# A graph kernel whose gather issuer waits for a later landing before each group

## The chip, the core and the metric

The kernel runs on one core of one Trainium2 chip. A core has TensorE (PE in the profile) for matrix products, VectorE (DVE) and ScalarE (ACT) for elementwise work, GpSimd (POOL), which here issues the indirect gathers, and SyncE (SP), which issues DMAs and passes on semaphores. The metric is the device time of one launch in microseconds (us); lower is better.

## The reference

Two graph networks run one after the other on one graph with 6250 nodes and 100000 edges, sorted by destination. Everything is float32.

```
x = layernorm(x + L0(x)); x = layernorm(x + L1(x))
L0: three times  h = elu(layernorm(conv(h) * sigmoid(a)) ), then a last conv
    conv(h) = segment_sum((h @ W)[src] * norm, dst) + b       widths 128, 256, 256, 128
L1: twice        q, k, v = projections of layernorm(x) with position and degree terms
    att = sum over 16 of q[dst] * k[src], 8 heads, softmax over the edges of a node
    x = x + (segment_sum(v[src] * alpha, dst) @ Wo); x = x + feed_forward(x)
```

For each edge a row of the source node has to be fetched by its index, in each of the six passes (four convolutions, two attention layers).

## The kernel before

The six passes run in order. Each writes its node rows into a table in HBM (`tables[p]`, 128 float32 a row in passes 0 and 3, 256 in passes 1, 2, 4 and 5), and then fetches the rows of the edges' sources from it. Edges are cut into columns of 128 edges, and four columns (GC = 4) make a group, 512 edges. A gather is one indirect DMA on GpSimd (L1449): 128 rows, one for each partition, into one slot of `ring`. The ring has 28 slots, which is RG = 7 groups, one lap. A convolution pass gathers 112 groups (its first ten node tiles are summed from a dense count matrix `adjacency` instead), an attention pass 196: 840 groups and 3360 gathers in all.

On the consumer side, SyncE waits for the four landings of a group (L1355, or L1388 in attention) and counts `group_landed` up (L1356, L1389). TensorE then sums a convolution's group by matmuls of ring slots with one-hot masks (L1969; VectorE makes the masks at L807); in attention VectorE multiplies queries with the landed keys (L1024) and values with the softmax weights (L1044), and TensorE adds the messages (L1873). When a group has been used, VectorE (L864, L874) or ScalarE (L1584) counts `groups_freed` up.

On the producer side, `gather_lap` issues one lap. Before each group q it waits for `groups_freed` (L1446): the slots must be free. For q > 0 it first waits at L1444 for the landing semaphore of one of the four gathers of the group before. Each ring slot j has its own semaphore `landed[j]`, which counts 16 for each landing. The group before q has the slots q\*4-4 to q\*4-1. The kernel before waits for slot q\*4-3, the second of the four. No such wait stands ahead of q = 0, so 6 of 7 groups have it: 720 of the 840. At q = 3 the indices of the next lap are copied (L1434).

SyncE's own waits, the buffers, the order on all engines and the bytes moved are the same in both kernels.

Of the kernel before, what the change touches and what calls it, by code (L numbers as in the profile page):

```python
# [16 lines left out]
GC = 4  # L17
# [39 lines left out]
def build_gnn(nc, w, out):  # L57
# [84 lines left out]
    with ExitStack() as ctx:  # L142
# [6 lines left out]
        def sem(name):  # L149
            return ctx.enter_context(nc.semaphore(name))  # L150
# [197 lines left out]
        landed = [sem(f"landed_{j}") for j in range(RING)]  # L348
# [1049 lines left out]
        def _(pool):  # L1398
# [33 lines left out]
            def stage(half, col):  # L1432

                pool.tensor_copy(idx_stage[:, half, :], src_idx[:, bass.ds(col, RING)]).then_inc(idx_staged, 1)  # L1434

            def gather_lap(p, lap, half, staged, ahead_col):

                for q in range(RG):
                    if q == 0:
                        pool.wait_ge(idx_staged, staged + 1)  # L1440
                        pool.sem_inc(staging_seen, 1)

                    if q > 0:
                        pool.wait_ge(landed[q * GC - 3], lap * 16 + 16)  # L1444
                        pool.sem_inc(slots_seen, 1)
                    pool.wait_ge(groups_freed, lap * RG + q + 1)  # L1446
                    pool.sem_inc(slots_seen, 1)
                    for j in range(q * GC, (q + 1) * GC):
                        pool.indirect_dma_start(  # L1449
                            ring[:, j, 0:WIDTH[p]], None, tables[p][:, :],  # L1450
                            bass.IndirectOffsetOnAxis(ap=idx_stage[:, half, j:j + 1], axis=0),
                        ).then_inc(landed[j], 16)
                    if q == RG // 2:


                        pool.wait_ge(group_landed, lap * RG + 1)
                        pool.sem_inc(staging_seen, 1)
                        stage(1 - half, ahead_col)
# [6 lines left out]
            for p in range(CONVS):  # L1465


                pool.wait_ge(rows_written, 16 * stores_before(p))
                if p > 0:
                    pool.sem_inc(groups_freed, 2)  # L1470
                    pool.wait_ge(idx_staged, p * (2 * laps + 1))
                    pool.sem_inc(staging_seen, 1)
                stage(0, lap_col(0))
                with pool.Fori(0, laps) as two:
                    for half in range(2):
                        lap = two * 2 + half
                        gather_lap(p, p * 2 * laps + lap, half, p * (2 * laps + 1) + lap, lap_col(lap + 1))
            for p in range(CONVS, PASSES):


                pool.wait_ge(rows_written, 16 * stores_before(p))
                if p == CONVS:
                    pool.sem_inc(groups_freed, 2)
                before = CONVS * (2 * laps + 1) + (p - CONVS) * (LAPS * sweeps + 1)
                pool.wait_ge(idx_staged, before)
                pool.sem_inc(staging_seen, 1)
                stage(0, 0)
                with pool.Fori(0, sweeps) as s:
                    with pool.Fori(0, LAPS // 2) as two:
                        for half in range(2):  # L1490
                            lap = two * 2 + half
                            gather_lap(p, CONVS * 2 * laps + ((p - CONVS) * sweeps + s) * LAPS + lap, half,
                                       before + s * LAPS + lap, (lap + 1) * RING)
# [729 lines left out]
```

## Time and profile before

| what | value |
|---|---|
| median of 3 runs | 6456.78 us (6453.93 to 6461.71) |
| profiled execution, its own time | 6453.93 us |
| its span, first to last instruction | 6452.1 us |
| PE busy | 4547.5 us (70%) |
| DVE busy | 3845.7 us (60%) |
| POOL busy | 3405.0 us (53%) |
| mean granted TensorE clock | 0.847 |

The span and the execution's time are 1.8 us apart. No engine is busy all the time; the work is a ring of producers and consumers, and the chain of waits tells which of them ended last at each place. A POOL busy time counts the gathers' issue alone, about 0.95 us each; waiting isn't in it.

### The profile page before, as it was taken

Reading aid. Unit: us, or ns where it says so; the run is one execution under the profiler, and the core shown is the slowest. Engines: PE = TensorE matmul, PEld = TensorE weight load, DVE = VectorE, ACT = ScalarE, POOL = GpSimd, SP = SyncE. Lnnn points to the kernel's source line nnn. Section 1 sums busy time; section 2 is a strip of 40 time slices with the busy share of each in tenths; the row PEclk is TensorE's granted clock in tenths of the full one; section 3 lists DMA queues with packets and bytes.
Section 4 is the critical chain, followed back from the end, with each engine's and each line's share of the span. In section 5 each row is a group of like instructions: output and inputs, shape, how many; then the busy total and the mean of one; then the engine's idle time right before and its main releaser. Section 6 shows DMA issues by size and latency. Waiting matters only on the chain.

```text
span 6452.1 us, 115362 instructions
## 1 busy us (share of the span) xinstructions
PE 4547.5 (70%) x24609; PEld 3555.7 (55%) x24740; DVE 3845.7 (60%) x10619; ACT 677.2 (10%) x1598; POOL 3405.0 (53%) x3512
## 2 busy tenths in 40 slices
PE   2577766677889799987677666666677666665665
PEld 1121155566777677775566445555566545555565
DVE  8644447774444534444355566776677667766676
ACT  0001100000000000000011100111122200111111
POOL 0000067764765557654777577765444377765552
PEclk9995678777999999998789798888888888887787
DMA  1001143323444344433333244443333244543332
GB/s 52 20 40 61 79 140 101 106 87 100 144 135 137 108 149 139 131 114 118 98 109 121 73 138 138 143 124 111 102 104 101 85 137 137 142 118 105 104 107 59
DMA packets 308327, 696.19 MB, mean 108 GB/s; under 512 B 68879, under 2 KB 118156, under 8 KB 306822
## 3 DMA queue, kind: packets, MB, share of 16 engines
q0 software_dynamic: 146944, 381.90, 21.1%
q10 hardware_dynamic: 94620, 196.31, 8.9%
q1 hardware_dynamic: 66538, 115.35, 5.9%
q8 instruction: 97, 1.59, 0.1%
q14 instruction: 128, 1.05, 0.1%
HBM read 625.45 MB, written 67.83 MB: 107 GB/s over the span
## 4 chain that ended last, share of the span: by engine, by line
PE 35%; DVE 21%; issue 18%; POOL 12%; DVEq 7%; DMA 7%; POOLq 0%; SPq 0%; ACT 0%; ACTq 0%
POOL ring L1449 11%; PE acc_ps L1969 8%; DMA ring<-rows,idx_stage 6%; PE bank L1949 4%; PE acc_ps L1873 4%; PE q_ps L1864 2%; PE bank L2011 2%; DVE even_rows L601 2%; DVE wide L1024 2%; DVE dots L1027 2%; PE bank L1934 2%; DVE msg L1044 1%; PE bank L2123 1%; PE bank L2151 1%; PE acc_ps L1834 1%
## 5 line engine op out<-in xcount | busy, mean ns | idle before, releaser
L1449 POOL DMA_INDIRECT ring<-rows,idx_stage x3360 | 3360.5, 1000 | 1883.6 <-issue 949.8
L1969 PE MATMUL acc_ps<-ring,masks 128*128 x4800 | 1010.3, 360 | 344.0 <-DVE masks L807 169.8
L807 DVE SCALAR_TENSOR_TENSOR masks<-dst_f,neg_first,lane 128x256 f32<-128x256 f32 x1200 | 545.3, 484 | 1045.6 <-PE acc_ps L1969 897.4
L1969 PEld LDWEIGHTS acc_ps<-ring,masks 128*128 128x128 f32 x4800 | 822.8, 214 | 482.2 <-issue 419.3
L1873 PE MATMUL acc_ps<-msg,masks 128*128 x3904 | 689.3, 330 | 466.0 <-DVE msg L1044 465.6
L1873 PEld LDWEIGHTS acc_ps<-msg,masks 128*128 128x128 f32 x3904 | 606.8, 229 | 560.8 <-issue 556.5
L1864 PE MATMUL q_ps<-odd_rows,conv_only 128*128 (+1 forms) x3904 | 621.1, 314 | 402.6 <-DVE conv_only L814 395.0
L1864 PEld LDWEIGHTS q_ps<-odd_rows,conv_only 128*128 128x128 f32 x3904 | 553.7, 221 | 453.5 <-issue 444.9
L1434 POOL COPY idx_stage<-src_idx 128x28 int32 (+1 forms) x126 | 38.4, 305 | 1072.3 <-DVE bias_part L746 808.7
L814 DVE TENSOR_SCALAR conv_only<-conv_only,node_id 128x512 f32 x488 | 236.4, 497 | 344.9 <-PE q_ps L1864 215.3
L835 DVE SCALAR_TENSOR_TENSOR masks<-dst_f,neg_first,lane 128x512 f32<-128x512 f32 x488 | 366.6, 751 | 106.2 <-PE acc_ps L1873 84.1
L1024 DVE TENSOR_TENSOR wide<-q_ps,ring 128x512 f32 x392 | 270.6, 690 | 188.2 <-SPq L1389 155.1
L729 DVE TENSOR_SCALAR ring<-ring 128x784 f16 x434 | 184.1, 424 | 316.2 <-PE q_ps L1835 117.3
L1027 DVE TENSOR_REDUCE dots<-wide 128x32 f32<-128x512 f32 x392 | 269.0, 686 | 13.4
L1044 DVE TENSOR_TENSOR msg<-ring,msg x392 | 268.9, 686 | 1.2 <-ACT msg L1577 0.6
L1577 ACT ACTIVATE msg<-logits x392 | 89.1, 227 | 1625.2 <-DVE logits L1035 1598.7
L601 DVE TENSOR_TENSOR even_rows<-lane_bf,even_rows 128x1024 bf16<-128x1024 bf16 x196 | 239.0, 1220 | 29.3 <-PE bank L1800 19.5
L1800 PE MATMUL bank<-even_rows 128*128 128x49 bf16 x1568 | 90.6, 208 | 228.5 <-DVE even_rows L603 228.2
L2011 PE MATMUL bank<-conv_only,wide 128*128 128x256 f32 x490 | 177.0, 484 | 87.9 <-DVE rows L998 87.9
L1800 PEld LDWEIGHTS bank<-even_rows 128*128 128x128 bf16 x1568 | 68.9, 111 | 252.8 <-DVE even_rows L603 251.9
L1745 ACT ACTIVATE wide<-q_ps 128x512 f32<-128x512 f32 (+2 forms) x75 | 38.9, 519 | 1574.8 <-PE q_ps L1849 1568.2
L1845 PE MATMUL q_ps<-bias_rows,zeros_bf 128*128 128x512 bf16 x520 | 139.4, 392 | 45.3 <-DVE wide L1024 35.0
(304 smaller groups left out, 6186.0 us busy)
## 6 DMA issues: line engine op xcount, KB each, us to landing
conv_only<-dst_rows SPq DMA_DIRECT2D x396, 256.0 KB, 3.3
ring<-rows,idx_stage POOLq DMA_INDIRECT x3360, 3.0
adjacency<-odd_rows ACTq DMA_DIRECT2D x10, 3136.0 KB, 8.9
conv_only<-adjacency ACTq DMA_DIRECT2D x70, 384.0 KB, 3.9
msg<-adjacency ACTq DMA_DIRECT2D x60, 384.0 KB
wide<-adjacency ACTq DMA_DIRECT2D x60, 384.0 KB
turn_b<-adjacency ACTq DMA_DIRECT2D x60, 384.0 KB
part<-adjacency ACTq DMA_DIRECT2D x30, 448.0 KB, 4.0
```

Source lines behind the costliest of these rows:

```text
L601: vec.tensor_tensor(one_lo[:, j0:j1, :], lane_bf[:, :].unsqueeze(1).broadcast_to([P, k, P]), lo_f[:, e, bass.ds(b * HC + j0, k)].unsqueeze ...
L807: return vec.scalar_tensor_tensor(out=to, in0=dst_f[:, bass.ds(col + 2 * h, 2)].unsqueeze(2).broadcast_to([P, 2, P]), scalar=neg_first[:, ...
L835: vec.scalar_tensor_tensor(out=to, in0=dst_f[:, bass.ds(col, GC)].unsqueeze(2).broadcast_to([P, GC, P]), scalar=neg_first[:, bass.ds(t, 1) ...
L1024: vec.tensor_tensor(qk[:, :, :], q_ps[:, k, :].rearrange("p a (c f) -> p (a c) f", f=D), ring[:, bass.ds(slot, GC), 0:D], ALU.mult).then_i ...
L1027: vec.tensor_reduce(dots[:, :, :], qk[:, :, :].rearrange("p c (h d) -> p c h d", h=H), AX_X, ALU.add).then_inc(edge_step, 1)
L1044: vec.tensor_tensor(msg[:, k, :, 0:D].rearrange("p a c (h d) -> p (a c) h d", h=H), ring[:, bass.ds(slot, GC), D:KV].rearrange("p c (h d) ...
L1449: pool.indirect_dma_start(ring[:, j, 0:WIDTH[p]], None, tables[p][:, :], bass.IndirectOffsetOnAxis(ap=idx_stage[:, half, j:j + 1], axis=0) ...
L1864: ins = pe.matmul(to, mask_t[:, u, j, :], q_rows[:, bass.ds(t + u, 1), :].rearrange("p a f -> p (a f)"), start=u == 0, stop=u == nxt)
L1873: ins = pe.matmul(acc(t, 0, MSG), masks[:, 1 if shared else 0, j, :], msg[:, bass.ds(g & 1, 1), j, :].rearrange("p a m -> p (a m)"), start ...
L1949: ins = pe.matmul(to, parts(p)[q % PART_RING][:, r * P:(r + 1) * P], rows_in[p][:, m, 0:WIDTH[p]], start=False, stop=m == TILES - 1)
L1969: ins = pe.matmul(to, masks[:, u, j, :], rhs, start=False, stop=final and j == GC - 1)
L2011: pe.matmul(to, pair_t[:, i * K + k, :], conv_w[p][:, k, :], start=k == 0, stop=False)
```

## The change

The wait ahead of a group moves on by one gather: the issuer of group q now waits for the third gather of the group before, not for the second. Nothing else differs.

```
                     if q > 0:
-                        pool.wait_ge(landed[q * GC - 3], lap * 16 + 16)
+                        pool.wait_ge(landed[q * GC - 2], lap * 16 + 16)
                         pool.sem_inc(slots_seen, 1)
                     pool.wait_ge(groups_freed, lap * RG + q + 1)
                     pool.sem_inc(slots_seen, 1)
```

No row of any engine moves; only the semaphore that stands behind a wait is another. On GpSimd, at the start of a lap in a pass (`landed_1` is the second slot, `landed_5` the sixth), the kernel before has:

```order
L1449 DMA ring<-rows,idx_stage 128x128 x3
L1444 ISA
L1446 REGISTER_ALU [waits landed_1]
L1449 DMA ring<-rows,idx_stage 128x128 [waits groups_freed]
L1449 DMA ring<-rows,idx_stage 128x128 x3
L1446 REGISTER_ALU [waits landed_5]
```

and in the same place on GpSimd the changed kernel has:

```order
L1449 DMA ring<-rows,idx_stage 128x128 x3
L1444 ISA
L1446 REGISTER_ALU [waits landed_2]
L1449 DMA ring<-rows,idx_stage 128x128 [waits groups_freed]
L1449 DMA ring<-rows,idx_stage 128x128 x3
L1446 REGISTER_ALU [waits landed_6]
```

The four gathers of a group stand as one row with the wait for free slots and one of x3; the wait ahead of them names the slot one further on.

## Rows read from the trace of the kernel before

**Rows 1.** The page: the span, and the chain that ended last.

```profile
span 6452.1 us, 115362 instructions
...
PE 35%; DVE 21%; issue 18%; POOL 12%; DVEq 7%; DMA 7%; POOLq 0%; SPq 0%; ACT 0%; ACTq 0%
POOL ring L1449 11%; PE acc_ps L1969 8%; DMA ring<-rows,idx_stage 6%; PE bank L1949 4%; PE acc_ps L1873 4%; PE q_ps L1864 2%; PE bank L2011 2%; DVE even_rows L601 2%; DVE wide L1024 2%; DVE dots L1027 2%; PE bank L1934 2%; DVE msg L1044 1%; PE bank L2123 1%; PE bank L2151 1%; PE acc_ps L1834 1%
```

**Rows 2.** Who waited for whom, whole span: us, times, longest.

```profile
POOL ring L1449 <- ACTq L1584: 496.3, 139, 9.7
...
POOL ring L1449 <- DMA ring<-rows,idx_stage: 198.0, 162, 4.6
...
PE acc_ps L1969 <- SPq L1356: 168.4, 79, 5.6
...
POOL ring L1449 <- DVEq L874: 164.4, 45, 18.6
DVE wide L1024 <- SPq L1389: 155.1, 105, 3.8
...
POOL ring L1449 <- DVEq L864: 71.7, 29, 4.8
...
PE q_ps L1934 <- DMA conv_only<-adjacency: 10.6, 9, 3.4
...
PE bank L1934 <- DMA part<-adjacency: 7.6, 1, 7.6
```

**Rows 3.** POOL's timeline in pass 2: start, duration, what, idle before.

```profile
2407.99 0.95 POOL L1449 DMA_INDIRECT ring<-rows,idx_stage  x1 [0.30 <-issue]
2409.24 0.94 POOL L1449 DMA_INDIRECT ring<-rows,idx_stage  x1 [0.30 <-issue]
```

**Rows 4.** The chain in pass 3, in order of time: start, us, what.

```profile
3117.22 0.94 POOL ring L1449
...
3118.47 1.21 POOL ring L1449
...
3119.98 0.61 POOL ring L1449
3120.59 0.06 issue
...
3121.52 0.95 POOL ring L1449
```

**Rows 5.** L1449 in six stretches: window, us, busy (gathers), PEclk, DMA share, GB/s.

```profile
869.10:1268.30 399.20, 302.14 (x289) 0.80 0.33 100
1596.80:1886.50 289.70, 206.31 (x213) 0.96 0.46 140
2292.50:2606.60 314.10, 221.48 (x228) 0.97 0.48 146
3055.20:3638.00 582.80, 425.12 (x432) 0.83 0.35 105
3677.20:4261.30 584.10, 416.57 (x412) 0.87 0.48 139
5081.90:5666.50 584.60, 419.77 (x412) 0.85 0.48 139
```

**Rows 6.** Issue to landing of L1449's gathers, in the six stretches in order.

```profile
DMA to landing us min/median/max: 2.4/2.6/4.9
...
DMA to landing us min/median/max: 2.7/2.8/5.6
...
DMA to landing us min/median/max: 2.7/2.8/6.4
...
DMA to landing us min/median/max: 2.4/2.6/5.7
...
DMA to landing us min/median/max: 2.7/3.4/4.6
...
DMA to landing us min/median/max: 2.7/3.6/5.5
```

More of the change, by code:

```diff
@@ L1443, in gather_lap @@
                     if q > 0:
-                        pool.wait_ge(landed[q * GC - 3], lap * 16 + 16)
+                        pool.wait_ge(landed[q * GC - 2], lap * 16 + 16)
                         pool.sem_inc(slots_seen, 1)
```

## The prediction, as it was made before the changed kernel ran

> **What bounds the kernel now.** I read the chain that ended last first. POOL's gathers hold 11% of it and the transfers into the ring another 6% [rows 1], so nodes' rows arrive late over a good part of the span, though POOL is busy only 53% of it. The list of waits shows both sides of the ring. On the consumers' side TensorE stood 168.4 us for late groups (79 times) and VectorE 155.1 us (105 times) [rows 2]: 324 us in which the producer was late. On the producer's side POOL stood 496.3 + 164.4 + 71.7 = 732 us for slots to come free, 139 + 45 + 29 = 213 times [rows 2]. So at about 213 of the 840 groups the consumers are the slow side, and a later start of a gather costs nothing as long as the ring stays ahead; at the others POOL issues without rest, and anything that slows it is passed on once the ring's lead is used up.
>
> How tight is POOL where it issues without rest? A gather takes 0.95 us and 0.30 us lie before the next, 1.25 us a step, so four take 5.01 us [rows 3]. To find where this rules I cut the passes into stretches in which groups follow each other faster than one in 6.2 us. Six long ones remain, one in each pass [rows 5]: 72, 53, 57, 108, 103 and 103 groups (gathers by 4), 496 of 840, in 2754.5 us together. That is 5.55 us a group, near POOL's own 5.01.
>
> **What the change adds.** POOL's stream meets the wait while the fourth gather of a group is being issued, so what counts is the time from a group's first issue to the next group's. Two candidates end it: the four issues, 5.01 us; and the gated path, which is the issue of the awaited gather, its landing, and the way from the released wait to the next issue. The last part I read from a place where the gate rules: the wait ends at 3120.59 and the next gather begins at 3121.52, 0.93 us [rows 4]. The awaited gather there is the second, begun at 3117.22, so it was released 3.37 us after its start; the third began 1.25 us later, at 3118.47.
>
> Before, the gated path is 1.25 + landing + 0.93. With the median landings of 2.6 and 2.8 us [rows 6] that is 4.78 and 4.98 us, just inside 5.01: the wait is almost free, and only late landings show (198.0 us of idle time put down to the ring's DMA [rows 2]). After, it is 2.50 + landing + 0.93. Even the shortest landing, 2.4 us, makes 5.83 us, above 5.01. So the new wait rules every group that isn't held by full slots. What it adds is the whole of the second issue step, about 1.2 us, where the old one had no room left.
>
> Behind the waiting instruction stand, on POOL, the wait for free slots, four gathers and once a lap the index copy of 0.2 to 0.5 us, which is too early in need to matter. SyncE waits for those gathers, TensorE and VectorE for SyncE. The first group of a lap has no such wait. A lap thus takes 6 gated periods and one of 5.01 us.
>
> **The sum.** For each stretch: lap period / 7, by its groups, less the time that it took [rows 5, 6].
> - Pass 0, landing 2.6: gated 6.03, mean (6 x 6.03 + 5.01) / 7 = 5.88; 72 groups make 423.7, took 399.2: +24.5.
> - Pass 1, 2.8: gated 6.23, mean 6.06; 53 make 321.0, took 289.7: +31.3.
> - Pass 2, 2.8: 57 make 345.2, took 314.1: +31.1.
> - Pass 3, 2.6: 108 make 635.5, took 582.8: +52.7.
> - Pass 4, 3.4: gated 6.83, mean 6.57; 103 make 676.7, took 584.1: +92.6.
> - Pass 5, 3.6: gated 7.03, mean 6.74; 103 make 694.4, took 584.6: +109.8.
>
> Together +342 us. Two things of unknown size stand against each other. The ring's lead and the waits of consumers for other things absorb some of it. Outside the stretches, and through landings above the median, there is more. I take off 42, an eighth, since the passes begin with an empty ring and a steady deficit cannot be covered by a lead that is spent once: +300. Against the profiled execution's 6453.9 us this gives 6753.9; the median of the runs lies 2.9 us higher, so 6757 us, 4.7% slower.
>
> **Bounds.** Below: every landing at the least of its stretch, 2.4 or 2.7 us [rows 6], gives means of 5.71 and 5.97 us and +12, +27, +26, +34, +31, +30 = +160. If each stretch also lives on a lead of one group (5 us) and consumers absorb a little, about +115 is left. Above: all 627 groups that do not wait for slots, 6/7 of them gated, each later by a full issue step: 627 x 6/7 x 1.25 = +672. I stay nearer to the stretches, where 496 x 6/7 x 1.25 = +531 would be the most, because they are where the profile shows the need.
>
> **A rule of the Trainium skill against it.** The landing carries this sum, and the trace has it at 2.4 to 3.6 us in these stretches [rows 6]. The Trainium skill, page "DMA: Bandwidth & Descriptors", section "Anatomy of one DMA — SWDGE (gpsimd) path", puts a DMA issued by GpSimd at about 2.0 us plus its bytes at 436 GB/s. By it a 64 KB gather (passes 0 and 3) takes 2.15 us and a 128 KB one 2.30, which would make the gated periods 5.58 and 5.73 us and the sum an estimated +26 us, of 11 in pass 3. The trace doesn't agree for these gathers while other transfers run, and its numbers are used.
>
> **Rivals.**
> - *Hidden after all (+13 to +115, 6530 us).* Landings shorten once gathers are spaced out: at rest they would go to the least of each stretch, and the lead does the rest. For it: landing varies from 2.4 to 6.4 us, so something queues. Against it: the DMA engines' share is 0.33 to 0.48 in the stretches [rows 5], and the least is already enough for +160. Halving that gives +75.
> - *No change.* The wait for slots ends last anyway. For it: 732 us of such waits. Against it: they are 213 of 840. 6457 us.
> - *Faster.* The DMA engines are freed for the count matrix's parts, which TensorE waits for in the dense tiles (10.6 + 7.6 us, the largest two such waits [rows 2]); taken away wholly, about -20 us, 6437 us. It decides only if the gated period keeps a lap at the 5.55 us a group that the stretches have, which needs a landing of about 2.2 us (7 x 5.55 less 5.01, by 6, less 3.43); none is under 2.4.
> - *Much slower (over +390, 6880 us).* TensorE waits in more and longer pieces and its granted clock falls. It is 0.96 and 0.97 in the stretches of passes 1 and 2, where TensorE has dense parts beside the ring, and 0.83 in pass 3, which has the tightest ring [rows 5]. If passes 1 and 2 (about 1400 us) fell to 0.83, 1400 x 0.13 = 182 us more would run at 1.2 instead of 2.4 GHz, up to 91 us of work; with the same in the attention passes, another 30 or so: +300 + 120 = +420.
> - *The skill's landing.* If the landings fell to what that page states, +26, 6480 us; its chance is counted in "hidden".
>
> **How the numbers follow.** Forecast (+115 to +390): 0.68. Much slower: 0.12. Hidden: 0.12. No change: 0.03. Faster: 0.05. A measurement of this kernel tells 0.2%, 13 us, from no change. Faster by more than that 0.05, within it 0.03, slower 0.92. The range reaches from inside the hidden case to half of the much slower one, 6565 to 6920 us.
>
> **What would show it.** In the changed kernel, POOL's timeline in a streaming place should have gaps of 1.2 to 1.5 us before a group's first gather (0.30 now) for six groups of seven, and 0.30 at the seventh. Idle time of POOL put down to the ring's DMA or to issue should rise by some 500 us or more, that for freed slots should fall. TensorE's wait on L1356 and VectorE's on L1389, 324 us now, should about double, with passes 3 to 5 growing most: about +50, +90 and +110 us. Wrong would be the landing step, if the medians drop below 2.4 us; the gate step, if gaps stay at 0.30; and the propagation step, if POOL's gaps are there but the consumers' waits do not grow.

## The result, and the profile after

The changed kernel takes 6792.65 us (median of 4 runs, 6784.47 to 6805.76) against 6459.24 us for the kernel before on the same chips: 5.14% slower, ratio 1.0514, 95% interval 1.0488 to 1.054, some 333 us. The forecast was 6757 us, 4.7% slower, in a range of 6565 to 6920.

The page of the changed kernel has these lines where the one before has [rows 1]:

```profile
span 6786.3 us, 115362 instructions
...
PE 4680.9 (69%) x24609; PEld 3667.0 (54%) x24740; DVE 3844.6 (57%) x10619; ACT 676.7 (10%) x1598; POOL 3378.6 (50%) x3512
...
PE 30%; issue 18%; DVE 16%; DMA 16%; POOL 12%; DVEq 7%; POOLq 1%; SPq 0%; ACT 0%; ACTq 0%
```

The instructions are the same. VectorE and ScalarE are busy as long as before, POOL 26 us less. In the chain of waits the share of DMA went from 7 to 16%: the path now runs through the landings. TensorE is busy 133 us longer (4680.9 against 4547.5) with the same 24609 matmuls, at a mean granted clock of 0.812 against 0.847.

The chain in order of time in pass 3 of the changed kernel (start, us, what) shows one gate:

```profile
3198.27 0.94 POOL ring L1449
3199.22 0.30 issue
3199.52 2.61 DMA ring<-rows,idx_stage
3202.14 0.03 issue
...
3202.34 0.75 issue
3203.09 0.94 POOL ring L1449
3204.03 0.30 issue
```

The gather begun at 3199.52 is the third of its group. It lands at 3202.14, and the next group's first gather begins at 3203.09, 0.95 us later. The fourth gather, issued at 3200.77, had left the engine free since 3201.71. POOL's timeline at the same place (start, duration, what, idle before it) shows the group period:

```profile
3203.09 0.94 POOL L1449 DMA_INDIRECT ring<-rows,idx_stage  x1 [1.38 <-DMA ring<-rows,idx_stage]
3204.34 0.94 POOL L1449 DMA_INDIRECT ring<-rows,idx_stage  x1 [0.30 <-issue]
3205.59 0.94 POOL L1449 DMA_INDIRECT ring<-rows,idx_stage  x1 [0.30 <-issue]
3206.84 0.94 POOL L1449 DMA_INDIRECT ring<-rows,idx_stage  x1 [0.30 <-issue]
3209.02 0.94 POOL L1449 DMA_INDIRECT ring<-rows,idx_stage  x1 [1.24 <-DMA ring<-rows,idx_stage]
```

From 3203.09 to 3209.02 are 5.93 us; four steps of 1.25 were 5.01 before [rows 3]. The gap ahead of a group is 1.24 to 1.38 us here, in place of 0.30.

Who waited for whom in the changed kernel, whole span (us, times, longest), to be read against [rows 2]:

```profile
POOL ring L1449 <- DMA ring<-rows,idx_stage: 1006.1, 575, 5.5
POOL ring L1449 <- issue: 867.4, 2655, 3.3
...
PE acc_ps L1969 <- SPq L1356: 304.6, 107, 5.9
POOL ring L1449 <- ACTq L1584: 304.4, 82, 9.8
DVE wide L1024 <- SPq L1389: 288.5, 131, 4.3
...
POOL ring L1449 <- DVEq L874: 53.9, 29, 13.3
```

POOL's idle time for the ring's landings rose from 198.0 to 1006.1 us, 1.75 us for each of the 575 waits, so many gaps are longer than the ones shown. Its waits for free slots (L1584 and L874 here) fell from 660.7 to 358.3. The consumers' waits for late groups, L1356 and L1389, rose from 323.5 to 593.1, by 270 us: most of the 333.

Pass by pass, from a pass's first gather to its last, all engines in each stretch (us; busy and count for PE, PEld, DVE, ACT, POOL; clock, DMA share, GB/s). The kernel before:

```profile
817.40:1500.00 682.60, 454.19 (x3245) 395.22 (x3245) 448.10 (x1085) 37.51 (x69) 479.20 (x464) 0.76 0.35 106
1545.60:2234.90 689.30, 600.28 (x2639) 491.51 (x2637) 303.94 (x894) 41.43 (x67) 442.68 (x464) 0.95 0.46 140
2279.40:2979.70 700.30, 626.20 (x2935) 519.12 (x2933) 307.92 (x903) 54.00 (x88) 443.44 (x463) 0.96 0.43 131
3029.10:3641.80 612.70, 424.06 (x2556) 356.03 (x2556) 289.38 (x1075) 48.20 (x141) 443.67 (x464) 0.83 0.38 115
3677.20:4982.20 1305.00, 885.79 (x5218) 745.66 (x5283) 911.89 (x2401) 193.14 (x513) 787.25 (x812) 0.85 0.42 122
5081.90:6360.80 1278.90, 824.88 (x4952) 712.33 (x5017) 890.13 (x2291) 154.66 (x380) 795.12 (x812) 0.82 0.42 122
```

and the changed kernel:

```profile
818.90:1547.50 728.60, 476.90 (x3256) 416.23 (x3257) 449.57 (x1088) 37.49 (x69) 474.85 (x464) 0.73 0.33 99
1589.50:2319.50 730.00, 617.70 (x2660) 502.23 (x2659) 306.22 (x897) 41.43 (x67) 438.78 (x464) 0.94 0.43 132
2357.40:3094.20 736.80, 640.88 (x2941) 529.62 (x2940) 309.19 (x906) 54.00 (x88) 438.06 (x464) 0.94 0.41 124
3140.60:3836.50 695.90, 456.01 (x2556) 382.85 (x2556) 290.61 (x1078) 47.86 (x141) 436.25 (x464) 0.79 0.34 101
3871.10:5245.50 1374.40, 918.76 (x5218) 772.12 (x5283) 912.10 (x2406) 193.45 (x513) 785.09 (x812) 0.82 0.40 115
5344.10:6698.10 1354.00, 855.66 (x4952) 737.87 (x5017) 890.69 (x2298) 154.63 (x380) 791.45 (x812) 0.80 0.40 116
```

The passes grew by 46, 41, 37, 83, 69 and 75 us, 351 in all; the pieces between and after them lost 17, which leaves the 334 of the span.

The prediction's six stretches can be cut out of the changed kernel too, from the same gather to the same gather. L1449 in them (window, us, busy and gathers, PEclk, DMA share, GB/s), to be read against [rows 5]:

```profile
877.70:1337.40 459.70, 300.77 (x289) 0.73 0.30 89
1640.60:1982.50 341.90, 206.00 (x213) 0.94 0.41 125
2371.80:2741.40 369.60, 220.73 (x228) 0.93 0.42 128
3169.10:3832.70 663.60, 418.36 (x432) 0.79 0.31 92
3871.10:4548.80 677.70, 410.71 (x412) 0.80 0.42 122
5344.10:6019.10 675.00, 414.17 (x412) 0.81 0.42 122
```

They grew by 60.5, 52.2, 55.5, 80.8, 93.6 and 90.4 us, from 2754.5 to 3187.5: 433 us, 100 more than the whole kernel. The parts of the passes outside them became 82 us shorter, and the pieces between passes the 17 above. Inside the stretches POOL's idle time put down to landings went from 139 to 636 us, and its waits for free slots only from 42 to 52; those for SyncE stayed under 3 us. A slower consumer, and so TensorE's lower clock, can hold up the gathers only through such waits; they account for 10 of the 433 us.

### The profile page after: what moved, and what is told of

Same layout as the page of the kernel before. It is cut to its first block, busy times and chain, and to the rows that moved or that the text cites. A ratio compares the mean times of both kernels' runs of the same rounds, so it can differ in the third digit from the quotient of the medians.

```text
span 6786.3 us, 115362 instructions
## 1 busy us (share of the span) xinstructions
PE 4680.9 (69%) x24609; PEld 3667.0 (54%) x24740; DVE 3844.6 (57%) x10619; ACT 676.7 (10%) x1598; POOL 3378.6 (50%) x3512
## 3 DMA queue, kind: packets, MB, share of 16 engines
q14 instruction: 128, 1.05, 0.0%
## 4 chain that ended last, share of the span: by engine, by line
PE 30%; issue 18%; DVE 16%; DMA 16%; POOL 12%; DVEq 7%; POOLq 1%; SPq 0%; ACT 0%; ACTq 0%
DMA ring<-rows,idx_stage 15%; POOL ring L1449 12%; PE acc_ps L1969 7%; PE bank L1949 4%; PE acc_ps L1873 3%; PE q_ps L1864 2%; PE bank L2011 2%; PE bank L1934 2%; DVE even_rows L601 1%; PE bank L2123 1%; DVE dots L1027 1%; DVE wide L1024 1%; DVE msg L1044 1%; DVEq L729 1%; PE bank L2151 1%
## 5 line engine op out<-in xcount | busy, mean ns | idle before, releaser
L1449 POOL DMA_INDIRECT ring<-rows,idx_stage x3360 | 3336.0, 993 | 2261.4 <-DMA ring<-rows,idx_stage 1006.1
L1969 PE MATMUL acc_ps<-ring,masks 128*128 x4800 | 1041.8, 369 | 469.5 <-SPq L1356 304.6
L1969 PEld LDWEIGHTS acc_ps<-ring,masks 128*128 128x128 f32 x4800 | 847.2, 220 | 612.5 <-issue 547.0
L1873 PE MATMUL acc_ps<-msg,masks 128*128 x3904 | 724.2, 342 | 502.7 <-DVE msg L1044 502.5
L1873 PEld LDWEIGHTS acc_ps<-msg,masks 128*128 128x128 f32 x3904 | 636.8, 239 | 605.0 <-issue 601.4
L1864 PE MATMUL q_ps<-odd_rows,conv_only 128*128 (+1 forms) x3904 | 636.1, 320 | 393.7 <-DVE conv_only L814 387.1
L1864 PEld LDWEIGHTS q_ps<-odd_rows,conv_only 128*128 128x128 f32 x3904 | 570.2, 227 | 441.5 <-issue 433.5
```

Source lines behind the costliest of these rows:

```text
L1449: pool.indirect_dma_start(ring[:, j, 0:WIDTH[p]], None, tables[p][:, :], bass.IndirectOffsetOnAxis(ap=idx_stage[:, half, j:j + 1], axis=0) ...
L1864: ins = pe.matmul(to, mask_t[:, u, j, :], q_rows[:, bass.ds(t + u, 1), :].rearrange("p a f -> p (a f)"), start=u == 0, stop=u == nxt)
L1873: ins = pe.matmul(acc(t, 0, MSG), masks[:, 1 if shared else 0, j, :], msg[:, bass.ds(g & 1, 1), j, :].rearrange("p a m -> p (a m)"), start ...
L1969: ins = pe.matmul(to, masks[:, u, j, :], rhs, start=False, stop=final and j == GC - 1)
```

## The experiments

Theory A: the place of the gate sets a group's period on POOL, the larger of 5.01 us and k x 1.25 + landing + 0.93 (k = 0 to 3 for the first to the fourth gather), and what POOL loses is passed on to the consumers. Its rivals are named in the expectations. Ratios are against the kernel before, run beside each.

| run | what | us | ratio | 95% interval |
|---|---|---|---|---|
| e2_none | no gate | 6361.2 | 0.984 | 0.9817 to 0.9862 |
| e1_first | gate at the 1st gather | 6370.94 | 0.9848 | 0.9825 to 0.9872 |
| before | at the 2nd | 6459.24 | 1 | |
| after | at the 3rd | 6792.65 | 1.0514 | 1.0488 to 1.054 |
| e3_fourth | at the 4th | 7489.08 | 1.1583 | 1.1549 to 1.1617 |
| e4_filler | 2nd, and a filler | 6710.01 | 1.0377 | 1.0354 to 1.04 |
| e5_conv | 3rd in convolutions alone | 6663.22 | 1.0327 | 1.0301 to 1.0353 |
| e6_attn | 3rd in attention alone | 6591.52 | 1.0214 | 1.0191 to 1.0237 |
| e7_alternate | 3rd at q = 1, 3, 5 | 6639.47 | 1.0274 | 1.0252 to 1.0295 |
| e9_even | 3rd at q = 2, 4, 6 | 6621.05 | 1.0239 | 1.0217 to 1.026 |
| e10_q1 | 3rd at q = 1 | 6556.73 | 1.0143 | 1.012 to 1.0166 |
| e8_fill8 | after, more fillers on TensorE | 6802.16 | 1.0532 | 1.0509 to 1.0555 |

**The gate at the first gather.**

```
-                        pool.wait_ge(landed[q * GC - 3], lap * 16 + 16)
+                        pool.wait_ge(landed[q * GC - 4], lap * 16 + 16)
```

> The wait names the first gather of the group before (one earlier than in the kernel before). Theory A (the gate's place sets a group's period: the larger of 5.01 us and k x 1.25 + landing + 0.93, k = 0 here): the gated path is 3.5 to 4.5 us and rules only behind late landings, so most of the 198 us of idle time put down to the ring's DMA goes; about 75 us faster than before, 6385 us, and the lap in streaming places goes to 7 x 5.01 to 5.1 us. Theory B (the wait is a throttle on gathers in flight that pays): landings lengthen by 0.2 us or more and the time stays at 6455 us or rises.

6370.94 us, ratio 0.9848: by the ratio 98 us faster than before, where about 75 were expected. POOL's idle time for landings in this kernel:

```profile
POOL ring L1449 <- DMA ring<-rows,idx_stage: 76.0, 131, 3.6
```

down from 198.0 us. The time is as theory A has it, and the old gate turns out to have cost about 1.5%. The pace expected for streaming places, 5.01 to 5.1 us a group, was not reached: the six stretches without any gate (next run) still take 5.4. The traces of this run and the next hold no landing times, so whether landings lengthen, the first half of theory B, is not seen; its second half, that the time stays or rises, is wrong.

**No gate.**

```
-                    if q > 0:
-                        pool.wait_ge(landed[q * GC - 3], lap * 16 + 16)
-                        pool.sem_inc(slots_seen, 1)
```

> No wait for a landing ahead of a group at all; only the wait for free slots stays. Theory A: the same as with the first gather or a little better, 6370 to 6385 us. Theory B: more gathers pile up, landings lengthen, no faster than before (6455 us or more), and clearly slower than the kernel that waits for the first gather.

6361.2 us, ratio 0.984, no different from the first gather's within the intervals and the fastest kernel of this study: 1.6% better than before, and 6.4% better than the changed kernel (0.984 / 1.0514 = 0.936). A throttle on the gathers in flight buys nothing here. The window of pass 3, same columns as above:

```profile
3013.50:3596.20 582.70, 418.88 (x2556) 354.05 (x2556) 289.54 (x1075) 48.20 (x141) 439.58 (x463) 0.84 0.40 120
```

582.7 us against 612.7 before and 695.9 after, so the consumers can take a group in 5.2 us. In attention the passes were 1280.2 and 1256.6 us. The six stretches take 2667.5 us, 5.38 us a group, where they took 5.55 before.

**The gate at the fourth gather.**

```
-                        pool.wait_ge(landed[q * GC - 3], lap * 16 + 16)
+                        pool.wait_ge(landed[q * GC - 1], lap * 16 + 16)
```

> The wait names the fourth and last gather of the group before. Theory A: gated period 3.75 + landing + 0.93 = 7.2 to 8.0 us in nearly all of the 720 gated groups; POOL rules all passes, +750 us with median landings and up to +1150 with the mean ones, 7200 to 7600 us; the step from the changed kernel is larger than the step to it (333 us), because no pass has consumers as slow as 7 us a group. Theory C (a fixed cost a group for each gather later, e.g. by TensorE's clock alone): another 333 us, about 7125 us.

7489.08 us, ratio 1.1583, inside theory A's 7200 to 7600. By the ratios, the step from the third to the fourth gather costs 690 us, twice the 333 of the step from the second to the third, and the step from the first to the second only 98. A fixed cost for each place (theory C) is out; a maximum of two paths, which the gate wins more and more often, is what bends like this. Waits in this kernel:

```profile
POOL ring L1449 <- DMA ring<-rows,idx_stage: 1931.3, 653, 6.6
```

653 waits of 720 gates, 3.0 us each.

**A delay without a landing.**

```
                         pool.wait_ge(landed[q * GC - 3], lap * 16 + 16)
                         pool.sem_inc(slots_seen, 1)
+                        pool.memset(pad[:, :], 0.0).then_inc(padded, 1)
+                        pool.wait_ge(padded, lap * (RG - 1) + q)
+                        pool.sem_inc(slots_seen, 1)
```

> The wait stays at the second gather as before; instead a small memset of GpSimd and a wait for its end stand ahead of each gated group, which delays its first gather by about the same 1.2 us whatever the gathers do. Theory A: only POOL's rate matters, so the gaps ahead of gated groups are 1.2 to 1.8 us and the time is 250 to 480 us above before, 6700 to 6930 us. Rival D (what costs is that fewer gathers are in flight, or the landing wait itself): the time stays within 100 us of before.

POOL's timeline in pass 3 of this kernel:

```profile
3204.07 0.94 POOL L1454 DMA_INDIRECT ring<-rows,idx_stage  x1 [0.30 <-issue]
3205.02 0.33 POOL L1448 MEMSET pad<- 128x256 bf16 x1
3206.30 0.95 POOL L1454 DMA_INDIRECT ring<-rows,idx_stage  x1 [0.96 <-POOL pad L1448]
```

From the fourth gather's end, 3205.01, to the next group are 1.29 us, as in the changed kernel. The time is 6710.01 us, ratio 1.0377, about 244 us above before: a wait on the third landing is not needed for most of the cost, a later issue is enough. Rival D put the time within 100 us of before and is out. A later issue also leaves fewer gathers in flight, so the run tells the delay from the landing, and not from that. The remaining 90 us up to the changed kernel are not told apart by this run; a fixed delay does not grow behind a late landing and a gate does, which fits the 1.75 us of the changed kernel's mean wait, but the split is argued and not measured.

**The two halves by pass.**

```
+                        pool.wait_ge(landed[q * GC - (2 if p < CONVS else 3)], lap * 16 + 16)   # e5_conv
+                        pool.wait_ge(landed[q * GC - (3 if p < CONVS else 2)], lap * 16 + 16)   # e6_attn
```

> The later gate in the four convolution passes alone. Theory A (each pass pays for its own late gathers): these passes grew by 46, 41, 37 and 83 us in the changed kernel's trace, 207 us, so about +200 us against before; the attention passes keep their 1305 and 1279 us. Theory C (a fall of TensorE's clock spreads the cost over all passes): the attention passes grow too, and the two halves don't add up to 333.

> The later gate in the two attention passes alone. Theory A: these grew by 69 and 75 us, 144, so about +140 us against before, and with the convolutions' run the two sum to 333 within 20. Theory C as in the other half.

+3.27% and +2.14% sum to 5.41%, with the intervals the whole's 5.14%. The attention passes of the first run, same columns as above, are those of the kernel before:

```profile
3876.60:5180.90 1304.30, 889.04 (x5218) 748.45 (x5283) 910.80 (x2401) 193.12 (x513) 785.60 (x812) 0.85 0.42 122
5280.60:6556.00 1275.40, 827.13 (x4952) 716.10 (x5017) 889.95 (x2291) 154.63 (x380) 789.91 (x811) 0.82 0.43 123
```

1304.3 and 1275.4 us at clocks of 0.85 and 0.82. In the second run the four convolution passes take 683.5, 688.4, 697.2 and 607.6 us, at most 5.1 us from before. Each pass pays for its own late gathers and nothing spreads.

**Half of the gates.**

```
+                        pool.wait_ge(landed[q * GC - (2 if q % 2 else 3)], lap * 16 + 16)       # e7_alternate
+                        pool.wait_ge(landed[q * GC - (3 if q % 2 else 2)], lap * 16 + 16)       # e9_even
+                        pool.wait_ge(landed[q * GC - (2 if q == 1 else 3)], lap * 16 + 16)      # e10_q1
```

> The later gate at every second group alone (q = 1, 3, 5 of a lap; q = 2, 4, 6 keep the old one). Theory A in its plain form, each gated group passes its delay on: half of the cost, +165 us. Theory E (threshold: a lap's mean period counts, and the consumers' 5.55 us a group in the stretches hides what stays under it): mean (3 x 6.03 + 4 x 5.01) / 7 = 5.45 to 5.6 us, nearly the consumers' own, so much less than half, +20 to +70 us.

+2.74%, 177 us: theory E, a threshold under which the ring's lead hides the delay, is wrong. The next run has the other half of the gates.

> The later gate at q = 2, 4, 6 alone, the complement of the run with q = 1, 3, 5, which cost 2.74%. Theory A (each late gate passes its delay on, no threshold): the two halves sum to the whole, 5.14%, so about +2.4% or 155 us, a little less than the odd half because q = 1 stands with the odd ones and waits in attention for the slowest landing of a lap. Theory F (the consumers' pace caps it: either half already uses up the lead and the second half comes on top of an emptied ring): each half costs less than half of the whole, under 2.2%, or the first half more than its share and both together more than the whole, over 2.8%.

+2.39%, 154 us. The two halves sum to 5.13%, the whole is 5.14%. The delays add up, with no threshold and no saving from doing all at once.

> The later gate at q = 1 alone, one of the six gates of a lap: 120 groups. Theory A: a sixth of the whole or somewhat more, +0.9 to 1.4% (55 to 90 us), as its period in the run with odd gates was 7.05 us against 5.5 before. Theory E (a lap's mean counts and the ring's lead hides one late group in seven): under 0.3%.

+1.43%, just above the 0.9 to 1.4% of theory A: 92 us for 120 gates, 0.77 us a gate. The other two odd gates then account for 85 us and the three even ones for 154, so 0.35 and 0.43 us a gate, if the costs add up: the first gate of a lap costs about double. By the spans of the passes this is so in attention alone, where q = 1 added 49 us for 56 gates (0.87 a gate) and the three even gates 76 for 168 (0.45). In the convolutions it was 42 for 64 (0.66) and 99 for 192 (0.52). The chain of the changed kernel in pass 4 shows a wait at q = 1:

```profile
3966.13 3.95 DMA ring<-rows,idx_stage
3970.07 0.03 issue
...
3970.28 0.76 issue
3971.03 0.94 POOL ring L1449
```

The third gather of a lap's first group took 3.95 us to land there, against 2.61 in pass 3 above. The eight gathers before the gate run without a pause, because q = 0 has no gate. That alone is not the reason, as the convolutions have it too: the median landing of a lap's third gather in the changed kernel is 3.9 and 3.8 us in passes 4 and 5, and 2.6 in passes 0 and 3.

**The clock.**

```
-    EDGE_FILL = 5
+    EDGE_FILL = 8
```

> The changed kernel with eight instead of five filler matmuls of TensorE after each query spread in attention (EDGE_FILL). Theory C: TensorE's granted clock (0.82 and 0.80 in passes 4 and 5 of the changed kernel) rises and the time falls by 20 us or more, which would make the clock a sizeable part of the 333 us there. Theory A: the fills lie in TensorE's path or in idle time, the clock gains little, and the time is the same or up to 100 us longer.

6802.16 us, ratio 1.0532 against 1.0514: no different within the intervals. Pass 4 of this kernel, same columns:

```profile
3888.60:5265.50 1376.90, 936.04 (x5413) 769.71 (x5478) 911.69 (x2406) 193.30 (x513) 788.06 (x811) 0.84 0.40 115
```

The granted clock rose from 0.82 to 0.84 and the pass took 1376.9 us against 1374.4. In pass 5 it rose from 0.80 to 0.83, and 1354.0 us became 1349.9. In attention, at least by this means, a better clock gives nothing back that can be told from nothing. The fillers take time themselves (195 more matmuls a pass, 17 us more PE busy in pass 4), so a gain of that size could be hidden in it. For the stretches the waits for free slots above say the same without the fillers.

## Why the prediction was right, and where it missed

The gate and its way to the consumers were right; three sizes were not, and the total came out closer than its parts by luck.

- *The gate step* held: the released wait to the next issue is 0.95 us, and the idle time of POOL put down to landings and to issue rose by 726 us (198.0 + 949.8 to 1006.1 + 867.4; "some 500 or more"), while that for free slots fell. The 0.93 of [rows 4] was less sure than the prediction put it, since no transfer stands in the chain there; the chain shown above has one, and in the filler's run the memset ends at 3205.35 and the next gather begins at 3206.30, 0.95 us again. The gaps shown are 1.24 to 1.38 us (1.2 to 1.5 forecast), but the mean of the 575 waits is 1.75.
- *Propagation* held: the consumers' waits rose from 324 to 593 us. By pass, L1356 rose by 72 us in pass 3, L1389 by 58 and 75 in passes 4 and 5, for a forecast of 50, 90 and 110.
- *The sum over the stretches was too small*: +342 forecast, +433 measured. The miss is in the convolutions, 24.5 + 31.3 + 31.1 + 52.7 = 140 forecast and 60.5 + 52.2 + 55.5 + 80.8 = 249 measured; attention has 92.6 + 109.8 = 202 and 93.6 + 90.4 = 184. The sum gave every gate the median landing, and a gate waits for the late landings too (up to 6.8 us). It also used the clean step of 1.25 us, while a gather's mean busy time in the stretches is 0.97 to 1.05 us [rows 5] and not 0.95. No run parts the two. In attention the terms came out near with a landing that was too long: in the stretches of the changed kernel the median is 3.1 us in both, not 3.4 and 3.6.
- *The eighth taken off for the ring's lead* was too small. The sign was right: outside the stretches, where groups come more slowly, the kernel took 99 us less than before, for 42 forecast, and POOL's waits for free slots there shrank with it. So late gathers are in part made up where the consumers are the slow side. It is no threshold: half of the gates cost half (2.74% and 2.39% for 5.14%).
- *The total.* 433 less 99 makes 334, and 342 less 42 made 300. One term was 91 us too small and the other took off 57 us too little, so two misses stand behind a forecast within 33 us.
- *The step "the wait is almost free" missed.* The old gate cost 98 us (1.5%), taken away 1.6%. Medians of 4.78 and 4.98 us against 5.01 look like room, but behind every late landing the gate wins. About a third of what the stretches took above 5.01 us a group was this gate: 5.55 with it, 5.38 without any.
- *The rival by the Trainium skill's landing* (+26 us) fell. The Trainium skill, page "DMA: Bandwidth & Descriptors", section "Anatomy of one DMA — SWDGE (gpsimd) path", gives a fit from which an estimate is 2.15 and 2.30 us for 64 and 128 KB. The trace doesn't agree: these gathers' shortest landings in the changed kernel are 2.4 and 2.7 us, medians 2.6 (pass 0) and 3.0 (attention).
- *Hidden* and *faster* asked for landings that shorten once the gathers are spaced out. In passes 0, 1 and 2 the medians are 2.6, 2.8 and 2.8 us, as before [rows 6]. In attention they did shorten, over the whole passes from 3.2 and 3.4 to 3.0 us, so that step of *hidden* is in part true there; the gated path stayed well above 5.01 us, and nothing was hidden.
- *Much slower* had the right sign in its mechanism: the clock fell from 0.95 and 0.96 to 0.94 in passes 1 and 2, not to 0.83. TensorE's 133 us more of busy time go with the lower clock, as the matmuls are the same, but the stretches leave it at most 10 us of their growth. What it cost outside them stays open; those parts became shorter in all. The price of this rival was worked out too low: if the clock has the two levels 1.2 and 2.4 GHz, a fall of 0.13 in its mean is 26% of the time at the lower one, 364 of 1400 us and 182 us of work, not 182 and 91.

The landing times by pass, from the changed kernel's gathers (pass 0, then pass 4), to be read against [rows 6]:

```profile
DMA to landing us min/median/max: 2.4/2.6/6.8
...
DMA to landing us min/median/max: 2.7/3.0/4.8
```

The traces hold the landing of only some gathers, 360 in the kernel before and 840 in the changed one, and not of the same ring slots. At the three slots that both have, the medians in pass 4 went from 3.44 to 2.91 us and from 3.08 to 2.91, and at a lap's third gather from 3.38 to 3.91.

## What to carry to other kernels

A wait ahead of an issuer costs what its path exceeds the issuer's own pace, group by group: write both sums (awaited issue + landing + release against the issues themselves) and look at the tail of the landings, not at their median alone. A gate that seems to fit in the gap is worth one run without it; here it cost 1.6%. And an average pace of a stretch doesn't tell whose pace it is until the suspected limit has been taken away.

## What was not expected of the hardware

- A released wait reaches the next gather only 0.93 to 0.95 us later on POOL, three quarters of a gather's own 1.25 us step. With the usual gap of 0.30 us it is hidden in full only if the wait ends an estimated 0.65 us before the gather on the engine does.
- Whether spaced gathers land sooner depends on the pass: between the gate at the second gather and at the third, medians of passes 0 to 2 stayed at 2.6, 2.8 and 2.8 us, and those of the attention passes fell from 3.2 and 3.4 to 3.0, over the landings that the traces hold.
- The third gather of a lap took 3.95 us to land in attention at the place shown, and q = 1, which waits for it, costs double in these passes. SyncE's row loads are issued in attention alone and could be the reason; no run tried that.
